# First k transfers on ScalarE's queue, the router operand ahead of a context, and another order of contexts behind the routing indices

## The edit

Three things. In the first batch the three transfers of k into the stack are issued by ScalarE, each behind the k part that it carries, where SyncE issued them behind those of q. In the last attention step ScalarE copies the transposed router operand (x2T) before ctx_high(b - 1, 0). Behind the indices VectorE does the denominators and the context of batch 6 before the two last low weight parts, and the second head group of batch 7 behind the first block's h. One setup operation (bo scaled) also stands ahead of two casts.

```diff
@@ sync
             stack(0, q_stack[0], 0, 0)
-            stack(1, k_stack[0], 0, 0)
@@ scalar
             qk_high(0, 0)
             qk_high(1, 0)
+            for slot, part in ((0, HI), (1, HI), (2, LO)):
+                act.wait_ge(k_st if part == LO else k_hi, 1)
+                act.dma_start(k_stack[0][HD * slot:HD * (slot + 1), :, :].rearrange("p (a m) t -> p a (m t)", m=HG),
+                              qk_st[1][part][:, :, :].rearrange("p m t -> p (m t)")).then_inc(stack_in[0], 16)
             x_high(1)
@@ scalar, step
+                if final(b):
+                    x2_turn_out(b - 2)
                 if has(b - 1):
                     ctx_high(b - 1, 0)
-                if has(b - 2):
+                if has(b - 2) and not final(b):
                     x2_turn_out(b - 2)
@@ vector, setup
+            dve.tensor_scalar(bo[:, :], bo[:, :], tg[:, 0:1], None, ALU.mult).then_inc(setup_v, 1)
             dve.tensor_copy(io16[:, :, :], cst[:, C_IO:C_IO + P].unsqueeze(2).to_broadcast([P, P, CHUNK]))
             dve.tensor_copy(tok16[:, :], cst[:, C_TOK:C_BLK])
-            dve.tensor_scalar(bo[:, :], bo[:, :], tg[:, 0:1], None, ALU.mult).then_inc(setup_v, 1)
@@ vector, behind the indices
-            for buf in range(1, WC):
+            def last_low(buf):
+
                 c = ((B - 1) * WC + buf) * WE
...
             denominators(B - 2, 1)
             context(B - 2, 1)
             context_low(B - 2, 0)
+            last_low(1)
+            context_low(B - 2, 1)
+            last_low(2)
             denominators(B - 1, 0)
-            context_low(B - 2, 1)
             context(B - 1, 0)
-            denominators(B - 1, 1)
-            context(B - 1, 1)
             dve.wait_ge(idx_done, 4)
             loaded = load_experts(0)
             dve.wait_ge(bias_in, 48)
             dve.wait_ge(wlo_done, WC * B)
             first_out(0, 0, 0, e[0])
             h_out(0)
+            denominators(B - 1, 1)
+            context(B - 1, 1)
             residual(B - 2)
```

## The computation

```python
x = x + jnp.tanh(g_xattn[0]) * xattn(_layernorm(x), ctx_1024, Wq, bq, Wk, bk, Wv, bv, Wo, bo)
x = x + jnp.tanh(g_ffn[0]) * moe(_layernorm(x), Wg, W1, b1, W2, b2, W3, b3)

# xattn: 8 batches of 256 tokens, D = 256, 8 heads of 32, causal
attn = softmax(q @ k.T / sqrt(32) + causal)
out = (attn @ v) @ Wo.T + bo
# moe: 8 experts, the top 2 of each token
topv, topi = jax.lax.top_k(xt @ Wg.T, 2)
w = jax.nn.softmax(topv, axis=-1)
h = jax.nn.silu(xt @ W1[e].T + b1[e]) * (xt @ W2[e].T + b2[e])
out = sum over the two e of w * (h @ W3[e].T + b3[e])
```

## The kernel as it stood

| what | value |
|---|---|
| time, median of 3 | 386.63 us (384.47 to 388.46) |
| the profiled execution | 386.24 us, span 384.3 us |
| PE busy | 311.7 us, 81% |
| DVE busy | 278.2 us, 72% |
| ACT busy | 204.1 us, 53% |
| POOL busy | 206.4 us, 54% |
| mean granted TensorE clock | 0.943 |
| granted clock 14 to 18, 21 to 25, 25 to 31 us | 1.00, 0.50, 0.57 |
| granted clock 170 to 174, 174 to 177, 177 to 181 us | 0.51, 0.50, 0.58 |
| PE busy, 200 to 370 us | 164.01 of 170.00 us |
| DVE reciprocal, product behind it | 1.75 us, 0.42 us |

### Profiler output for the unedited kernel

The page is one execution under the profiler, slowest core; times in us unless marked ns, Lnnn a source line. Parts: engine busy times, 40 slices in busy tenths (PEclk is TensorE's granted clock), DMA queues, the critical chain, the costliest instruction groups (busy, mean ns, idle before and its releaser), DMA issues. The chain is left out here.

```text
span 384.3 us, 8838 instructions
## 1 busy us (share of the span) xinstructions
PE 311.7 (81%) x2870; PEld 219.6 (57%) x2892; DVE 278.2 (72%) x606; ACT 204.1 (53%) x334; POOL 206.4 (54%) x162
## 2 busy tenths in 40 slices
PE   1566879796877987637999999999999999999710
PEld 0455657574665665434566566666666666666510
DVE  3674699798989797898976889766666666666610
ACT  3357669777877686503455565344444444444310
POOL 6045658594958394313465456555555565555331
PEclk9959899999999899886999999999999999999985
DMA  7955455847384647891233333333333223233210
GB/s 242 290 196 105 147 142 206 190 151 218 125 205 137 193 131 188 288 341 49 59 109 55 58 50 57 67 46 63 52 55 58 45 44 57 47 55 49 29 14 0
DMA packets 29253, 44.35 MB, mean 115 GB/s; under 512 B 6592, under 2 KB 23104, under 8 KB 28832
## 3 DMA queue, kind: packets, MB, share of 16 engines
q1 hardware_dynamic: 21728, 34.38, 29.9%
q0 software_dynamic: 7488, 9.48, 15.4%
HBM read 29.06 MB, written 9.37 MB: 100 GB/s over the span
## 5 line engine op out<-in xcount | busy, mean ns | idle before, releaser
L783 PE MATMUL ps<-ffn_w_hi,xn 128*128 x312 | 100.8, 385 | 0.3 <-ACT xn L592 0.3
L738 POOL DMA_INDIRECT out<-y_out,scatter_rows x24 | 38.8, 1615 | 39.5 <-issue 17.3
L783 PE MATMUL ps<-ffn_w_lo,xn 128*128 x156 | 59.9, 384 | 0.0
L783 PE MATMUL ps<-ffn_w_hi,region_w 128*128 x312 | 57.5, 273 | 2.0 <-DVE region_w L1539 1.5
L728 POOL DMA_INDIRECT region_x<-token_rows,gather_rows x39 | 40.3, 1035 | 32.9 <-DVE region_w L1526 10.6
L657 POOL TENSOR_TENSOR ffn_w_lo<-region_w,ffn_w_hi 128x1024 f32 (+1 forms) x22 | 47.5, 2163 | 8.2 <-ACT region_w L455 8.1
L1526 DVE SCALAR_TENSOR_TENSOR region_w<-ps,region_a 128x512 f32<-128x512 f32 x78 | 50.2, 686 | 0.3 <-issue 0.3
L783 PEld LDWEIGHTS ps<-ffn_w_hi,xn 128*128 128x128 f16 x312 | 30.9, 99 | 34.1 <-issue 2.5
L586 ACT ACTIVATE region_w<-ps 128x512 f16<-128x512 f32 x39 | 23.3, 596 | 48.2 <-PE ps L1026 48.0
L783 PE MATMUL ps<-ffn_w_lo,region_w 128*128 x156 | 42.5, 273 | 0.0
L738 POOL DMA_INDIRECT out<-xn,scatter_rows x15 | 23.9, 1592 | 29.4 <-issue 15.9
(11 more groups left out here) (172 smaller groups left out, 718.2 us busy)
## 6 DMA issues: line engine op xcount, KB each, us to landing
region_w<-in_wffn SPq DMA_DIRECT2D x24, 512.0 KB, 4.2
region_a<-region_q SPq DMA_DIRECT2D x48, 128.0 KB, 3.4
region_a<-in_bffn SPq DMA_DIRECT2D x2, 1920.0 KB, 7.7
region_a<-in_y SPq DMA_DIRECT2D x8, 256.0 KB, 3.6
out<-region_x SPq DMA_DIRECT2D x8, 256.0 KB, 5.0
token_rows<-x2h SPq DMA_DIRECT2D x8, 256.0 KB
region_x<-in_x SPq DMA_DIRECT2D x1, 1792.0 KB, 11.0
region_a<-in_bffn SPq DMA_DIRECT2D x1, 1280.0 KB, 6.9
```

Source lines behind the costliest of these rows:

```text
L738: pool.indirect_dma_start(out_flat[0:known, :], bass.IndirectOffsetOnAxis(ap=idx_s[:, i:i + 1], axis=0), yo[place(i)], None, bounds_check= ...
L783: mm = pe.matmul(dst, left(a, k), right(c, k), start=(n == 0), stop=(n == 3 * kts - 1))
```

## Forecast, written ahead of the run

The prediction took hand-overs between engines to set the change, with TensorE busy 164 of 170 us after the first y product. Sum: +0.9 - 0.3 = +0.6 us, cut to +0.4, giving 387.0 us, range 384.8 to 389.0.

## On the chip

About level: a run takes 0.44% more time than it did.

| | before | after |
|---|---|---|
| median of 20 runs | 387.19 us (384.47 to 390.25) | 388.77 us (386.92 to 393.11) |
| ratio | | 1.0044, 95% interval 1.0026 to 1.0063 |
| profiled execution | 386.24 us, span 384.3 us | 387.41 us, span 385.5 us |
| PE, DVE busy | 311.7, 278.2 us | 311.4, 277.0 us |
| mean granted TensorE clock | 0.943 | 0.950 |

The kernel became 1.7 us slower (0.0044 x 387.19), and no engine does more work. The time is in waits. All ratios are taken over fast runs alone (one execution of the changed kernel, 393.11 us at a lower granted clock, is not among them), and so differ a little from the ratios of the medians.

The account below looks back on a forecast made before the run.

Parts of the forecast that it names:

- The pair's term: Behind VectorE's wait for the first block's products: the last reciprocal and product, 1.75 + 0.42 us, delay later work by 2.2 us.
- The pair's way, the residual of the last batch: Behind the indices: the last batch's residual, which releases the first y product, moves with the second block's output, 0.9 us later.
- TensorE is busy after it, so the delay stays: From the first y product on: TensorE is busy 164 of 170 us, so the 0.9 us delay stays.
- the low parts then gate the first block's products, at 174.8 instead of 176.05: Behind the indices: low weight parts, not gathered rows, set the first block's start, 1.3 us sooner, 0.4 of it the router.
- The cut of 0.2 us for a slow context_low: Behind the indices: the sum cut from +0.6 to +0.4 us because one context_low took 1.18 us beside GpSimd.
- The start, forecast 0.3 us: Kernel start: k transfers from ScalarE start the scores perhaps 1.3 us sooner; 0.3 us counted, as VectorE's setup lasts until 23.20.
- The router, forecast 0.4 us: Last attention step: x2T copied ahead of a context brings the logits and VectorE's routing chain forward by 0.4 us.
- The other side, a clock that stays up: First block's products: shorter stand keeps TensorE's clock up, 2.8 instead of 4.9 us, kernel near 384.8 us; over 1% faster 0.06.

## Afterwards

### Why the prediction was right, and which terms were off

The forecast was 387.0 us, 0.4 us slower; measured were 388.77 us, 0.44% or 1.7 us slower than before. The direction and the cause were right. The loss came out four times as large, near the upper end of the range (389.0 us), because gains set against it were too large or did not come.

**Main cause.** The last reciprocal (1.75 us) and the product behind it (0.42 us) were moved behind VectorE's wait for the first block's products. VectorE used to do them in time that it otherwise idles. Behind the wait they delay the second block's output, the last residual and so the first y product. With this pair alone moved in the kernel before, it took 389.91 against 387.20 us, ratio 1.0080 (1.0047 to 1.0112). With the whole change but the pair put back ahead of the wait it took 386.74 against 387.48 us, ratio 0.9980 (0.9955 to 1.0006). In the traces the distance from the end of the wait to the first y product was 11.78, 11.78 and 11.79 us in the three kernels with the pair behind, and 9.89 us before and 9.89 to 10.05 us in four profiles of kernels with the pair ahead.

**The pair's term: right.** Forecast 2.2 us, measured 1.89 us. Most of the difference is that a wait of VectorE of 0.18 us ahead of the third block's output is gone after the change.

**The pair's way, the residual of the last batch: right.** VectorE works with no gap above 0.15 us from the end of its wait to that residual, and the first y product waits for it: 1.41 us late. TensorE shows 0.84 us of the 1.89 as a longer wait ahead of the third block's products, since ScalarE works in order and had the last context ahead of the copy of these rows, and 1.04 us as a longer wait for the residual. The third block's products were still done before VectorE came to them, so the first of the two did not add to the delay.

**"TensorE is busy after it, so the delay stays": right for the blocks, but TensorE does not end the kernel.** The last block's output came 1.39 us late. The kernel ends with a chain of 39 scatter-adds, each behind the landing of the one before, and the last add started 5.00 us after its rows were ready (5.22 us before). The delay reached the end by the first adds: the second to the seventh started only 0.88 to 0.93 us behind their rows, so the chain began as late as the blocks (1.41 us), and its last add was 1.16 us late. With the pair ahead of the wait and both low parts behind the next context, one profile had its last block's output 1.70 us late and its last add only 0.04 us.

**The step that was mis-sized: "the low parts then gate the first block's products, at 174.8 instead of 176.05".** That was to end VectorE's wait 1.3 us earlier, 0.4 us of it from the router. It ended 0.48 us earlier, and the products started at 175.91 us. Counted from the row in which VectorE writes the indices of the gathers, the wait ended 0.10 us later than before (11.66 against 11.56 us), so the 0.9 us that the order was to win did not come at all. Not the low parts, done at 174.38 us, but the gathered rows gated the products. The forecast counted only the first gather, with 2.8 us to its landing, and it was 3.54 us; and TensorE transposes the second block's rows too before it multiplies. The second gather now started beside a low part and took 2.00 instead of 0.97 us. With the two low parts moved out of its way it took 0.98 us, in both profiles of that kernel, and the fourth gather, which then ran beside them, went from 0.95 to 1.60 us. The Trainium skill, "SBUF — State Buffer", section "SBUF: two separate sides", says that VectorE and GpSimd share one pair of ports under an exclusive lock, and that an operation of VectorE with two inputs from SBUF can hold it for its whole length against one of GpSimd that reads SBUF. The low part has two such inputs and the gather reads its indices there; the rest of the low part under which it started, 1.16 us, less 0.13 us, is what it took more. A low part that started 0.03 us behind a gather in the kernel before took its usual 1.22 us; so the lock for whichever starts first, of which that section speaks, shows here only where the low part is first.

**The cut of 0.2 us for a slow context_low: worth nothing.** That operation (the low f16 part of a context, on VectorE) took 1.18 us before and 0.48 us after. It stands ahead of VectorE's wait, so its time only made the wait longer, which grew from 1.20 to 4.19 us and not to the 2.3 us forecast.

**The start, forecast 0.3 us: not shown.** The first scores were to start 1.3 us sooner with k's transfers on ScalarE's queue. From the end of k's low part to the scores it took 4.20 instead of 4.64 us, and VectorE came to the first maxima at 23.68 instead of 23.32 us. Over all profiles this stretch is 4.20 to 5.35 us in the five with k on ScalarE's queue and 4.50 to 6.39 us in the three with k on SyncE's, so 0.44 us do not stand out. The three k transfers, issued one behind the other, took ScalarE's queue 1.98 us, and they could not begin before 16.77 us. The Trainium skill, "DMA: Bandwidth & Descriptors", section "Issuing engines are not separate DMA queues", says that another issuing engine saves the issue time alone. The trace agrees: the last k transfer's issue ended 1.10 us behind k's low part instead of 1.77 us, and the median time from issue to landing did not fall (3.6 us, before 3.2).

**The router, forecast 0.4 us: right.** From the transposes to the logits it took 2.70 instead of 3.10 us; it was 2.70 to 2.71 us in all five profiles with the new place and 3.10 to 3.11 us in all three with the old one. With the start and the router moves alone the kernel took 386.70 us, ratio 0.9970 (0.9934 to 1.0006): no loss, and a gain that this interval does not prove.

**The other side, a clock that stays up, did not come.** The granted clock was 0.50 over 170 to 177 us after the change, as TensorE had again stood 5.05 us. From the start of the first block's products to the end of VectorE's wait it was 4.78 us, before 5.12, and not the 2.8 us of a clock that stays up.

**The sum as measured**, at the first y product: -0.58 us at the indices (0.40 of it the router), +0.10 us from there to the end of VectorE's wait, +1.89 us behind it, +1.41 us, of the 1.7 us by the ratio. Where the last 0.3 us are is within the interval of 1.0 to 2.4 us and stays open. So does how one kernel, with both low parts behind the next context and the pair ahead of the wait, was timed at ratios of 0.9993 and 1.0014 (up to 1.0024 and 1.0050, that is 0.9 and 1.9 us). Its two profiles had the first y product 1.69 and 1.54 us later than before, but only 1.52 and 0.62 us when counted from the indices. A single profile thus places the first y product no better than to about 1 us, and the stretch behind the wait, the same within 0.16 us in all profiles of a kind, is what tells the kernels apart.

### What to carry to other kernels

Before an operation is moved behind a wait, look at how long the engine idles in that wait: 2.17 us of work that fitted into idle time cost 1.89 us once it stood behind it, since VectorE had next to no gap from that wait to the next thing that TensorE waited for. When an early start is to be won by bringing one operation forward, follow all inputs of what it releases, the second transfer as well as the first, and look at what the displaced operations now run beside. An engine that works in order hands a delay on also to work that doesn't depend on it, as ScalarE's context did to the next block's copy; whether that costs anything is read from the engine that has no gap. Look also at what ends the kernel: here it is the chain of scatter-adds and not TensorE, though TensorE is busy 165.41 us of the 170 from 200 to 370 us.

### What the runs showed of the hardware

A low part of VectorE (two inputs in SBUF, 1.22 us) lengthens a gather issued by GpSimd, and what counts is how much of the low part is left when the gather starts. With no low part left, a gather behind the indices took 0.94 to 0.98 us, the first of each kernel 1.18 us. From the starts and lengths of the rows:

| kernel and gather | low part left, us | gather, us | more than usual, us |
|---|---|---|---|
| whole change, second | 1.16 | 2.00 | 1.03 |
| whole change, third | 0.38 | 1.20 | 0.25 |
| pair put back ahead of the wait, second | 1.10 | 1.95 | 0.98 |
| start and router alone, first | 1.03 | 2.08 | 0.90 |
| pair alone moved, first | 0.86 | 1.91 | 0.73 |
| both low parts behind the next context, fourth | 0.78 | 1.60 | 0.65 |
| before, first | 0.12 | 1.18 | 0.00 |

The difference is 0.12 to 0.13 us each time. A low part that starts while the gather already runs costs it nothing: before, the second low part started 0.03 us behind the first gather, the gather took its 1.18 us, and the low part its 1.22 us.

An addition on GpSimd goes with the opposite: before, a context_low of VectorE started at 176.14 us beside GpSimd's addition of 175.75 to 177.02 us and took 1.18 us. In no other profile did the two meet behind the indices, and there it took 0.38 to 0.48 us.

The end of the kernel is a chain of 39 scatter-adds, each behind the landing of the one before. The last four after the change, in GpSimd's timeline:

```profile
363.64 1.54 POOL L743 DMA_INDIRECT out<-xn,scatter_rows  x1 [3.02 <-DMA out<-xn,scatter_rows]
368.23 1.54 POOL L743 DMA_INDIRECT out<-y_out,scatter_rows  x1 [3.05 <-ACT y_out L607]
372.42 1.54 POOL L743 DMA_INDIRECT out<-y_out,scatter_rows  x1 [2.65 <-DMA out<-y_out,scatter_rows]
375.96 1.54 POOL L743 DMA_INDIRECT out<-xn,scatter_rows  x1 [2.01 <-issue]
```

They start 3.54 to 4.59 us apart, and the last one starts 5.00 us after its rows are ready. Over the profiles of this case the chain from the first to the last add took 177.8 to 180.3 us, with the blocks at the same 4.56 us. In two profiles of one kernel it took 177.8 and 179.7 us. Differences of 1 to 2 us between single executions, in this case as large as the change itself, can come from there, and only repeated timing and a stretch cut out of the traces told the causes apart.
